# Attention scores in two goes of eight heads, heads paired on the two halves of the contraction rows

## The diff under test

Each pair of heads is now contracted over its own 64 partitions, one head on rows 0 to 63, its partner on rows 64 to 127, and the two are issued one after the other into different banks. The second query copy, its zeros and the wait for them go. Scores are made in two goes of eight heads, each go writing both banks; a go waits for all exponentials of the go before. Row maxima and exponentials of both quads of a go stand next to each other in their engines' order. TensorE's first go stands behind the first value product of the iteration, its second behind the second. In the last three sets of the final norms, epsilon is no longer added by VectorE: it is the bias of ScalarE's square root, read from a new column of constants.

```diff
--- before.py
+++ after.py
@@ -140,7 +140,7 @@
         taken_row = routes[:, 162 + B:162 + B + ALL_TILES]
         ropes = sb("ropes", [128, 2, 2, HD])
 
-        vec_cols = sb("vec_cols", [128, 2 + E * FT])
+        vec_cols = sb("vec_cols", [128, 3 + E * FT])
         gamma, beta = vec_cols[:, 0:1], vec_cols[:, 1:2]
         bout_bc = sb("bout_bc", [128, D])
         gateb_bc = sb("gateb_bc", [128, E])
@@ -170,7 +170,7 @@
         rope_cos = sb("rope_cos", [128, 2, CHUNK])
         rope_sin = sb("rope_sin", [128, 2, CHUNK])
         rot = sb("rot", [128, 2, CHUNK])
-        qT = sb("qT", [128, 2, 2, PAIRS, N])
+        qT = sb("qT", [128, 2, PAIRS, N])
         kT = sb("kT", [128, 2, PAIRS, N])
         v_sb = sb("v_sb", [128, 2, H * HD])
         probs = sb("probs", [128, QUADS, 4, N])
@@ -243,7 +243,7 @@
                 self.s_dev = sem(name + "_deviation_made") if tiles > 1 else None
                 self.tiles_done = 0
 
-            def moments(self, dve, tiles, at=0, made=None):
+            def moments(self, dve, tiles, at=0, made=None, late=False):
 
                 k = len(tiles)
                 self.tiles_done += k
@@ -256,6 +256,8 @@
                 for t in range(k):
                     dve.bn_aggr(self.mv[:, at + t, :], self.stats[:, at + t, :]).then_inc(self.s_mv, 1)
                 dve.wait_ge(self.s_mv, self.tiles_done)
+                if made is not None or late:
+                    return
                 dve.tensor_scalar(self.veps[:, at:at + k], self.mv[:, at:at + k, 1], EPS, None,
                                   ALU.add).then_inc(self.s_veps, 1)
 
@@ -267,8 +269,9 @@
 
             def deviation(self, act, n, k, at):
 
-                act.wait_ge(self.s_veps, n)
-                act.activation(self.veps[:, at:at + k], self.veps[:, at:at + k], ACT.Sqrt).then_inc(self.s_dev, 1)
+                act.wait_ge(self.s_mv, n * k)
+                act.activation(self.veps[:, at:at + k], self.mv[:, at:at + k, 1], ACT.Sqrt,
+                               bias=vec_cols[:, 2 + E * FT:3 + E * FT]).then_inc(self.s_dev, 1)
 
             def invert(self, dve, n, k, at):
 
@@ -304,7 +307,6 @@
         s_vec = sem("vec_cols_loaded")
         s_half = sem("half_set")
         s_ones = sem("ones_set")
-        s_blank = [sem("other_heads_blanked_by_GpSimd"), sem("other_heads_blanked_by_VectorE")]
         s_zeros = sem("zeros_set")
         s_wqkv_lo = [sem("wqkv_lo_made_by_VectorE"), sem("wqkv_lo_made_by_GpSimd")]
         s_xc = sem("xc_made")
@@ -585,8 +587,7 @@
                 if c % 2:
                     act.activation(kT[:, r, four, :], turned, ACT.Copy).then_inc(s_rotT_sb, 1)
                 else:
-                    act.activation(qT[0:HD, r, 0, four, :], turned[0:HD], ACT.Copy)
-                    act.activation(qT[HD:128, r, 1, four, :], turned[HD:128], ACT.Copy).then_inc(s_rotT_sb, 1)
+                    act.activation(qT[:, r, four, :], turned, ACT.Copy).then_inc(s_rotT_sb, 1)
 
             def iteration(t):
                 b = t.b
@@ -597,12 +598,12 @@
                 if t.has(0):
                     rotT_copy(b, t.ring(0), 2)
                     exps(b, 0)
+                    exps(b, 1)
                 drain(b, 0)
                 if t.has(-1):
                     probsT_copy(b - 1, 3)
                 if t.has(0):
                     rotT_copy(b, t.ring(0), 3)
-                    exps(b, 1)
                 if t.has(-2) or t.has(2):
                     act.wait_ge(s_turned, b + 3)
                 if t.has(-2):
@@ -625,6 +626,7 @@
                     rotT_copy(b + 1, t.ring(1), 0)
                 if t.has(0):
                     exps(b, 2)
+                    exps(b, 3)
                 if t.has(-2):
                     act.wait_ge(s_cneg, b - 1)
                     act.activation(cprobs[:, :], cdots[:, :], ACT.Exp, bias=cneg[:, 1:2], scale=CROSS_SCALE,
@@ -637,8 +639,6 @@
                     probsT_copy(b, 1)
                 if t.has(1):
                     rotT_copy(b + 1, t.ring(1), 1)
-                if t.has(0):
-                    exps(b, 3)
                 if t.has(-2):
                     act.wait_ge(s_cprobsT, b - 1)
                     act.activation(cprobsT[:, :], turn_ps[:, 0:N], ACT.Copy).then_inc(s_cprobsT_sb, 1)
@@ -708,9 +708,6 @@
         @block.gpsimd
         def _(pool):
             pool.memset(zeros[:, :], 0.0).then_inc(s_zeros, 1)
-            pool.wait_ge(s_zeros, 1)
-            pool.memset(qT[HD:128, 0, 0, :, :], 0.0).then_inc(s_blank[0], 1)
-            pool.wait_ge(s_blank[0], 1)
             pool.wait_ge(s_half, 1)
 
             def wqkv_low(c):
@@ -801,8 +798,6 @@
                     norm_x.root(pool, b + 4)
                 if b == -3:
                     pool.wait_ge(s_xc, 1)
-                    pool.memset(qT[HD:128, 1, 0, :, :], 0.0).then_inc(s_blank[0], 1)
-                    pool.wait_ge(s_blank[0], 2)
                 if b == -2:
                     pool.wait_ge(s_xc, 2)
                     wqkv_low(2)
@@ -862,7 +857,6 @@
             dve.memset(ones[:, :], 1.0).then_inc(s_ones, 1)
             dve.memset(euler[:, :], math.exp(INV_TEMP))
             dve.memset(half[:, :], -0.5).then_inc(s_half, 1)
-            dve.memset(qT[0:HD, :, 1, :, :], 0.0).then_inc(s_blank[1], 1)
 
             def rope_products(b, c):
                 dve.wait_ge(s_proj, 6 * b + c + 1)
@@ -1065,6 +1059,7 @@
                 b = t.b
                 if t.has(0):
                     row_max(b, 0)
+                    row_max(b, 1)
                 if t.has(-1) and b < ACT_HEADS:
                     heads_copy(b - 1, t.ring(-1), 0)
                 if t.has(-3):
@@ -1081,8 +1076,6 @@
                 if t.has(0):
                     recip(b, 0)
                 drain(b, 0)
-                if t.has(0):
-                    row_max(b, 1)
                 if t.has(-3):
 
 
@@ -1098,6 +1091,7 @@
                 drain(b, 1)
                 if t.has(0):
                     row_max(b, 2)
+                    row_max(b, 3)
                 if t.has(-1) and b < ACT_HEADS:
                     heads_copy(b - 1, t.ring(-1), 1)
                 if t.has(-2):
@@ -1132,8 +1126,6 @@
                     dve.wait_ge(s_y1, b)
                     norm_1.moments(dve, [y1[:, :]])
                 drain(b, 2)
-                if t.has(0):
-                    row_max(b, 3)
                 if t.has(3):
                     after(dve, s_turned, b + 2)
                     normed(norm_x, b + 4, xc[:, t.ring(3), :], x_all[:, b + 3, 0:D]).then_inc(s_xc, 1)
@@ -1192,7 +1184,7 @@
                                                    norm_f.rstd[:, at + i:at + i + 1], x_all[:, n0 + i, 0:D], ALU.mult, ALU.add)
                 ins.then_inc(s_y3, 1)
                 dve.wait_ge(s_y3, k + 1)
-                norm_3.moments(dve, [z2[:, k % Z_RING, i, :] for i in range(WIDE)], at)
+                norm_3.moments(dve, [z2[:, k % Z_RING, i, :] for i in range(WIDE)], at, late=k >= FIRST_SETS)
 
             def last_norm(k):
                 n0, n1 = SETS[k]
@@ -1319,17 +1311,18 @@
                     ins = pe.transpose(turn_ps[:, 2 * N:3 * N], xc[:, t.ring(2), :], ident[:, :])
                 ins.then_inc(s_turned, 1)
 
-            def scores(b, r, t):
-                pe.wait_ge(s_rotT_sb, 4 * b + (2 if t < 2 else 4))
-                after(pe, s_exp, 4 * b + t - 1)
-                if b == 0 and t == 0:
-                    pe.wait_ge(s_blank[0], 2)
-                    pe.wait_ge(s_blank[1], 1)
+            def scores(b, r, o):
+
+                pe.wait_ge(s_rotT_sb, 4 * b + 2 * o + 2)
+                after(pe, s_exp, 4 * b + 2 * o)
                 for j in range(4):
-                    pair, side = head_of(t, j)
-                    ins = pe.matmul(score_ps[t % 2][:, j * N:(j + 1) * N], qT[:, r, side, pair, :], kT[:, r, pair, :],
-                                    start=True, stop=True)
-                ins.then_inc(s_scores, 1)
+                    for side in range(2):
+                        pair, _ = head_of(2 * o + side, j)
+                        rows_of = slice(HD * side, HD * side + HD)
+                        ins = pe.matmul(score_ps[side][:, j * N:(j + 1) * N], qT[rows_of, r, pair, :], kT[rows_of, r, pair, :],
+                                        start=True, stop=True)
+                        if j == 3:
+                            ins.then_inc(s_scores, 1)
 
             def transpose_probs(b, t):
                 pe.wait_ge(s_probs, 4 * b + t + 1)
@@ -1440,10 +1433,11 @@
 
             def iteration(t):
                 b = t.b
+                if t.has(-1):
+                    values(b - 1, t.ring(-1), 0)
                 if t.has(0):
                     scores(b, t.ring(0), 0)
                 if t.has(-1):
-                    values(b - 1, t.ring(-1), 0)
                     transpose_probs(b - 1, 2)
                 if t.has(0):
                     transpose_rot(b, 2)
@@ -1456,8 +1450,6 @@
```

(10 more changed lines are left out.)

## What the kernel has to compute

```python
# x: (16, 128, 128); 16 heads of 64
xn = layernorm(x) * gamma + beta
q, k, v = split(xn @ w_qkv)                    # w_qkv (128, 3072)
qr, kr = rotate(q), rotate(k)
scores = einsum('bhid,bhjd->bhij', qr, kr) * 64 ** -0.5
probs = softmax(scores)
out = einsum('bhij,bhjd->bhid', probs, v)
x = layernorm(x + out @ w_out + b_out)
x = layernorm(x + causal_cross_attention(x, ctx, ctx))
x = layernorm(x + mixture_of_experts(x))       # 8 experts, top 2, GELU, its own layernorm (eps 1e-5) inside
```

## Baseline

| | before |
|---|---|
| median of 3 runs | 417.64 us (416.8 to 418.46) |
| the profiled execution: its time, its span | 417.5 us, 415.7 us |
| TensorE busy | 384.5 us (92%), 3164 matmul passes |
| ScalarE busy | 320.1 us (77%) |
| VectorE busy | 307.1 us (74%) |
| GpSimd busy | 290.3 us (70%) |
| chain that ended last | TensorE 54%, VectorE 14%, GpSimd 10%, ScalarE 9% |

### One profiled run, no edit

One profiled execution on the slowest core, in us unless ns is written; L12 is line 12 of the kernel. 1 busy time (PEld: TensorE's weight loads), 2 busy tenths in 40 slices (PEclk: granted clock), 3 DMA queues, 4 the chain that ended last, 5 costly groups with the idle time before them and its releaser, 6 DMA issues.

```text
span 415.7 us, 10858 instructions
## 1 busy us (share of the span) xinstructions
PE 384.5 (92%) x3164; PEld 349.4 (84%) x3164; DVE 307.1 (74%) x1016; ACT 320.1 (77%) x1104; POOL 290.3 (70%) x318
## 2 busy tenths in 40 slices
PE   7789999999999999999999999979789999999880
PEld 6568998989889989799898998968789999999780
DVE  6776879889898888987889879795444252338776
ACT  5488889788788898888879888767788677778612
POOL 6876667767686776568878887784466778887730
PEclk9999999999999999999999999988999999999995
DMA  7999700000000000000000000016356775789331
GB/s 231 254 416 393 227 2 15 2 13 14 2 13 4 13 13 2 16 3 27 26 10 28 15 27 28 8 40 200 97 149 164 217 213 155 208 268 281 94 109 38
DMA packets 34153, 41.94 MB, mean 101 GB/s; under 512 B 4560, under 2 KB 22992, under 8 KB 34096
## 3 DMA queue, kind: packets, MB, share of 16 engines
q1 hardware_dynamic: 29952, 34.61, 27.5%
q0 software_dynamic: 2496, 5.25, 3.5%
q10 hardware_dynamic: 1648, 1.39, 1.1%
HBM read 25.89 MB, written 15.34 MB: 99 GB/s over the span
## 4 chain that ended last, share of the span: by engine, by line
PE 54%; DVE 14%; POOL 10%; ACT 9%; issue 8%; DMA 4%; SPq 1%; ACTq 0%; DVEq 0%; POOLq 0%
PE ps L1330 9%; PE ps L1394 6%; PE ps L1350 5%; PE ps L1338 5%; PE ps L1499 5%; PE ps L1406 5%; ACT probs L566 4%; PE ps L1304 4%; PE ps L1283 3%; PE ps L1285 3%; PE ps L1284 3%; POOL y_tokens L762 3%; DMA y_tokens<-y_out,y_to 2%; POOL rot L743 2%; DVE rope_sin L873 1%
## 5 line engine op out<-in xcount | busy, mean ns | idle before, releaser
L566 ACT ACTIVATE probs<-ps,negmax 128x128 f32<-128x128 f32 x256 | 90.7, 369 | 16.5 <-DVE negmax L878 15.8
L743 POOL TENSOR_TENSOR rot<-rope_cos,rope_sin 128x512 f32<-128x512 f32 x64 | 82.2, 1286 | 22.0 <-DVE rope_sin L873 21.5
L528 ACT ACTIVATE g_sb<-ps,vec_cols 128x128 f32<-128x128 f32 x184 | 57.5, 365 | 19.1 <-PE ps L1394 17.8
L1330 PE MATMUL ps<-kT,qT 128*128 128x128 f32 x512 | 69.4, 279 | 0.0
L747 POOL TENSOR_TENSOR probs<-probs,rden 128x512 f32<-128x512 f32 x64 | 66.6, 1041 | 3.0 <-DVE rden L883 2.8
L1330 PEld LDWEIGHTS ps<-kT,qT 128*128 128x128 f32 x512 | 64.5, 194 | 1.7
L762 POOL DMA_INDIRECT y_tokens<-y_out,y_to x46 | 45.7, 993 | 20.3 <-DVE y_out L1026 13.6
L1394 PE MATMUL ps<-xT,w_in 128*128 128x128 f32 x368 | 56.4, 276 | 2.3 <-ACT g_sb L528 2.3
L1406 PE MATMUL ps<-w_sb,g_sb 128*128 x368 | 56.6, 277 | 1.3 <-DVE y_out L1026 1.2
L573 ACT ACTIVATE probsT<-ps 128x512 f32<-128x512 f32 x64 | 38.7, 605 | 24.8 <-PE ps L1338 24.8
L566 ACT ACTIVATION_READ_ACCUMULATOR probs<-ps,negmax 128x1 f32 x256 | 53.0, 207 | 0.0
(11 more groups left out here) (149 smaller groups left out, 853.1 us busy)
## 6 DMA issues: line engine op xcount, KB each, us to landing
w_in<-in_L_ffn_w_dram SPq DMA_DIRECT2D x46, 256.0 KB
x_slots<-zeros SPq DMA_DIRECT2D x8, 680.0 KB, 10.1
x_slots<-zeros SPq DMA_DIRECT2D x8, 408.0 KB, 13.7
x_in<-x_slots SPq DMA_DIRECT2D x46, 68.0 KB, 3.4
w_sb<-in_L_attn_w_qkv_dram SPq DMA_DIRECT2D x6, 256.0 KB, 4.9
y_pair<-y_tokens ACTq DMA_DIRECT2D x5, 256.0 KB, 4.7
ctx_in<-in_ctx_dram SPq DMA_DIRECT2D x16, 64.0 KB, 1.8
ctxT_in<-in_ctx_t_dram SPq DMA_DIRECT2D x16, 64.0 KB, 2.1
```

The source lines that it names most:

```text
L528: ins = act.activation(g_sb[:, u % 2, f, :], h_ps[which][:, j * SLOTS:(j + 1) * SLOTS], ACT.Gelu, bias=vec_cols[:, bass.ds(e * FT + (2 + f ...
L566: e = act.activation(probs[:, t, h, :], score_ps[t % 2][:, h * N:(h + 1) * N], ACT.Exp, bias=negmax[:, t, h:h + 1], accum_out=den[:, t, h: ...
L743: pool.tensor_tensor(o, co, si[:, :, ::-1, :], ALU.add).then_inc(s_rot, 1)
L1330: ins = pe.matmul(score_ps[t % 2][:, j * N:(j + 1) * N], qT[:, r, side, pair, :], kT[:, r, pair, :], start=True, stop=True)
```

## Timing with the edit

New time over old: 1.0238, so slower.

| | before | changed |
|---|---|---|
| median | 418.05 us (416.8 to 419.26) | 427.6 us (426.07 to 428.36) |
| ratio to before | | 1.0238, 95% interval 1.0203 to 1.0273 |
| span of the profiled execution | 415.7 us | 426.0 us |

What follows compares the result with a forecast made beforehand. The prediction took TensorE to bound the attention stage at 17.0 us per batch; 1.8 us saved by overlapping row halves, partly given back through coupled banks, left 15.9 us, 17 us less over 16 batches: 401 us, between 392 and 413.

Steps and rivals of the forecast that it cites:

- the forecast of 401 us: Whole kernel: predicted time 401 us, between 392 and 413; chance of faster 0.83, same 0.05, slower 0.12.
- TensorE is the limit before the change: Attention stage, about 40 to 300 us: TensorE bounds it, busy 39.87 of 40 us, one batch taking 17.0 us.
- Heads on the two halves of the rows overlap: Score passes on TensorE: a go falls from 1.76 to about 0.87 us, 1.8 us per batch, 28 us over 16 batches.
- The strongest way to the other side: Score passes: row halves don't overlap, bank coupling adds some 0.4 us per batch, time 424 us; slower given 0.12.
- ScalarE loses a query copy of 0.59 us: Attention stage, ScalarE: one of two query copies of 0.59 us goes, 9 us in all, but ScalarE isn't the limit.
- the sum, 15.9 us per batch: Attention stage: expected time per batch after savings and give-back, 1.1 x 16 = 17 us less in all.
- 0.7 us given back: Attention stage, per batch: coupled banks and work exposed to ScalarE offset part of the 1.8 us saving; not itemised.
- the product and the first maximum of a go are exposed to ScalarE: Attention stage: banks no longer alternate, so each go exposes product and first maximum to ScalarE; no separate size given.
- VectorE's 15.4 us of work per batch: Attention stage: VectorE has 15.4 us of work per batch early and 14.4 later, which the change leaves.
- The goes waiting for both banks: Attention stage: scores of a go must wait until both banks are read, giving back part of the gain.
- Epsilon on ScalarE, under 1 us: Final chain: the epsilon change takes out a small VectorE operation, saving under 1 us.

## Afterwards

### Why the prediction was wrong

The main cause: in the new order of ScalarE the eight exponentials of a go (the scores of eight heads), 2.75 to 2.90 us in one block, stand ahead of the copies that TensorE needs before it can make the next scores. The copy of the turned keys, and in the other half the copy that frees the bank for the next transposes, come after the block; scores come after those copies; and the next block comes after the transposes of probabilities that follow the scores on TensorE, and after their copy. That closes a ring through ScalarE and TensorE whose links run one at a time: 8.35 and 9.55 us in the two halves of a batch, read from the chain of the changed kernel, and 17.7 us per batch over 15 intervals, against 17.0 us before. With ScalarE's order of before put back and all else left as changed, the kernel took 413.0 us instead of 427.6, which is 1.0% under before (ratio 0.990, 0.987 to 0.993). So the rest of the change was a small gain, and this part more than took it away. It explains 14.6 of the 26.6 us between the forecast of 401 us and the 427.6 us measured; the other 12 us are in part the smaller gain told below, and for the rest open.

Point by point:

- TensorE is the limit before the change, at 17.0 us per batch and 39.87 of 40 us busy. This was rightly read, and it holds for before only: in the changed kernel TensorE was busy 36.09 of the same 40 us, with VectorE at 30.31 and ScalarE at 27.80. No engine was busy all the time.
- Heads on the two halves of the rows overlap, and 1.8 us per batch goes from TensorE. Right by mechanism, and somewhat too large. A go of sixteen passes was forecast at 0.87 us and takes 1.09 us of the chain. The four quads (products of four heads) of a batch took 3 x 0.89 + 0.99 = 3.66 us of the chain before, two goes take 2.18 us, and the gain is 1.5 us per batch. With the same passes ordered one half after the other a go took 1.64 us, and with the new order on products over 128 rows 1.98 us. The Trainium skill, "TensorEngine Tiling (Array Packing)", Key Properties, says that different tiles can work in parallel, and the 1.09 against 1.64 us agrees for the halves of the rows.
- The strongest way to the other side was halves that don't overlap, with 424 us. The time ended near there, but that is luck: the halves did overlap.
- ScalarE loses a query copy of 0.59 us, 9 us in all, and isn't the limit. The copies are made twice per batch, so 32 of them went, 18.9 us; its busy time fell by 21.2 us. But ScalarE's work was not off the path: its exponentials are 31% of the changed kernel's chain between 180 and 216 us, by their place in its order and not by its load of 28 of 40 us.
- The step that failed is the sum, 15.9 us per batch: 17.0 less 1.8, and 0.7 us given back, which no row prices. It took the stage as bound by work, TensorE's and then VectorE's 15.4 us, and put down for the coupling only that the product and the first maximum of a go are exposed to ScalarE. The new order of the engines' work, eight exponentials in one block ahead of the copies, it put at nothing, without a reason. The runs showed a batch of 17.7 us, and of 16.9 us with ScalarE's order put back. The new order of VectorE, ScalarE and TensorE on the products of before took 479.8 us, 15.3% over before (14.8 to 15.8). The changed kernel gives back 52 us of those 63.
- VectorE's 15.4 us of work per batch, which the change was to leave, were 30.31 / 40 x 17.7 = 13.4 us in the changed kernel. Its sixteen normalisations of the input (`xc`), the same instructions in both kernels, took 1017 ns on average before and 394 ns after, 10.0 of the 11.9 us by which VectorE's busy time fell. So a part of the busy time was none that the work as such needs; no run shows why these instructions were longer.
- The goes waiting for both banks were named as a cost. In the changed kernel the score passes show no wait for exponentials, so that was not the cause. It became one when the exponentials were split again and the goes also moved ahead of the value product: 22.6 us of TensorE's waits for exponentials over the kernel, and 423.0 us instead of 413.0.
- The goes stand behind the value product on TensorE. This was not the cause either: with both goes ahead of it, and the rest as changed, the kernel took 428.0 us.
- Epsilon on ScalarE, under 1 us: in the traces it is 13.9 us from the landing of the last pairs to the end, 14.8 before. That agrees, but no run changed this part alone, and from the last output projection to the end it is 116.2 us in both, so no gain from it is seen in the whole.

What stays open: with ScalarE's order put back, a batch took 16.9 us, not the 16 that was expected of it, and so under 0.2 us of TensorE's 1.5 us reached the batch. Its waits name VectorE's rope products behind the two maxima and GpSimd's normalised probabilities, and its chain from 180 to 216 us goes through GpSimd for the largest part (its three largest groups are 38%), but no run separated them. Nor was it tried how the old order of VectorE would do with the overlapped halves.

### What to carry to other kernels

When engines run fixed sequences coupled by semaphores, sum the ring that a new order closes, not only each engine's work: follow from one block of work to the copy queued behind it, to the engine that waits for that copy, and back to the block. Merging two short runs of work into one long block on an engine that is not the limit delays everything queued behind the block, and where another engine's next input is queued there, the block can become a link of a ring. A saving on the busiest engine is worth its sum only while that engine stays the limit, so keep small copies that another engine waits for ahead of long blocks.

### What the runs showed of the hardware

- Two heads on the two halves of the contraction rows, alternating between two banks, ran sixteen f32 passes of 128 columns in 1.09 us of the chain, a pitch of 0.07 us, nearly as fast as the value product on the halves of the columns (1.02 us). Their starts come in pairs 6 to 8 ns apart, and the pairs follow each other every 0.11 us, which is the pitch of single passes over 128 rows.
- The same passes ordered one half after the other took 1.64 us, and passes over 128 rows 1.98 us. The starts tell the difference: 64-row passes also follow each other every 0.11 us, but three pairs in the middle of the go, where the halves meet, start within 4 to 6 ns. In that order the banks alternate no more than the halves do, so no run separates the two in full. The run with passes over 128 rows argues against the banks alone: its eighth and ninth pass go to different banks, and they are 0.11 us apart like the others.
- The go of sixteen passes took 1.09 us and not eight pairs at 0.11 us, 0.9 us: behind the value product, its first pass starts 0.20 us after the last one of that product, and its second pair 0.21 us after the first (go at 190.26 us).
- In this ring a cost came out nearly one for one although every engine had idle time: 2 x 0.55 us per batch more for the scores made the batch 1.0 us longer, with TensorE idle for about a tenth of the stage.
